# Bias of the output projection added to the residual: by VectorE in 32 pieces, or by accumulating transfers

## The diff under test

The pieces, their buffers, VectorE's additions and the copy of the bias in SBUF go. SyncE's queue now copies a tile of the residual (128 x 2048, 1 MB) from `xn` to `xbo_scr`, DRAM to DRAM, and GpSimd's queue then adds the bias to it with a transfer that reads the bias row for each of the 128 rows and accumulates into DRAM. The eight tiles are handled in heads 3, 7, 8, 10 and 11. GpSimd's loads of the last value weights waited for all pieces; now the first accumulating transfer stands ahead of them in the queue.

```diff
@@ -115,16 +115,10 @@
     return (n + 1) % 3
 
 
-ROUND_OF_PIECE = {7 + i: i for i in range(14)}
 OTHER_X = dict(zip((2, 3, 4, 5, 7, 8, 9, 10), (12, 13, 14, 15, 8, 9, 10, 11)))
 
 
-HEAD_PIECES = {(0, tc): 14 + i for i, tc in enumerate((4, 5, 7, 8, 10, 11, 13, 14, 15))}
-HEAD_PIECES.update({(1 + i // 3, (4, 8, 14)[i % 3]): 23 + i for i in range(9)})
-
-
-def pieces_of(h):
-    return [HEAD_PIECES[h, tc] for tc in range(16) if (h, tc) in HEAD_PIECES]
+TILES_AT = {3: (0,), 7: (1, 2), 8: (3, 4), 10: (5, 6), 11: (7,)}
 
 
 def jobs(h):
...
@@ -540,28 +531,17 @@
                 e.dma_start(out=kbuf[h], in_=k_scr[h]).then_inc(s_kl[h % 2], 16)
                 e.dma_start(out=qbuf[h % 2], in_=q_scr[h]).then_inc(s_ql[h % 2], 16)
 
-            def load_piece(i):
-                if i >= 2:
-                    e.wait_ge(s_xbo[i % 2], 16 * (i // 2))
-                e.dma_start(out=xpiece[i % 2], in_=xn[half(i // 4, 128), half(i % 4, 512)],
-                            ).then_inc(s_xp[i % 2], 16)
-
-            def store_piece(i):
-                e.wait_ge(d_xbo, i + 1)
-                e.dma_start(out=xbo_scr[half(i // 4, 128), half(i % 4, 512)],
-                            in_=xpiece[i % 2]).then_inc(s_xbo[i % 2], 16)
+            def copy_residual(s):
+                if s >= 2:
+                    e.wait_ge(s_xbo[s % 2], 16 * (s // 2))
+                e.dma_start(out=xbo_scr[half(s, 128), :],
+                            in_=xn[half(s, 128), :]).then_inc(s_xp[s % 2], 16)
 
             e.wait_ge(pe_part, 24)
             e.dma_start(out=b1_sb[:], in_=b1b[:]).then_inc(s_late, 16)
-            e.dma_start(out=bo_bc[:], in_=bor.to_broadcast([128, 2048]),
-                        ).then_inc(s_bo, 16)
             for r in range(NQ):
                 if r > 0:
                     store_heads(r - 1)
-                if r + 1 in ROUND_OF_PIECE:
-                    load_piece(ROUND_OF_PIECE[r + 1])
-                if r in ROUND_OF_PIECE:
-                    store_piece(ROUND_OF_PIECE[r])
                 if r == 17:
                     e.wait_ge(s_st[0], 16 * 8)
                     e.wait_ge(s_st[1], 16 * 7)
@@ -569,7 +549,6 @@
                     load_head(0)
                     load_head(1)
             store_heads(NQ - 1)
-            load_piece(14)
             for h in range(14):
                 if 1 <= h < 13:
                     e.wait_ge(s_st[0], 16 * (2 if h < 2 else 11))
@@ -588,12 +567,10 @@
                     e.wait_ge(s_rst, 16 * h)
                     e.dma_start(out=rec, in_=rec_scr.rearrange("a b -> (a b)").unsqueeze(0)
                                 .to_broadcast([128, 1024])).then_inc(s_rec, 16)
-                for i in pieces_of(h):
-                    if i < 31:
-                        load_piece(i + 1)
-                    store_piece(i)
-            e.wait_ge(s_xbo[0], 256)
-            e.wait_ge(s_xbo[1], 256)
+                for s in TILES_AT.get(h, ()):
+                    copy_residual(s)
+            e.wait_ge(s_xbo[0], 64)
+            e.wait_ge(s_xbo[1], 64)
             e.wait_ge(pe_v, 48)
             e.wait_ge(pe_q, 4)
             e.wait_ge(pe_sc, 248)
@@ -686,6 +663,15 @@
                     load_x(OTHER_X[n])
             load(ident_sb[:], ident, s_id)
 
+            def add_bias_rows(h):
+
+                for s in TILES_AT[h]:
+                    e.wait_ge(s_xp[s % 2], 16 * (s // 2 + 1))
+                    e.wait_ge(d_norm, h)
+                    e.dma_start(out=xbo_scr[half(s, 128), :],
+                                in_=bor.to_broadcast([128, 2048]), accum_op=ALU.add,
+                                max_dma_last_dim=8192).then_inc(s_xbo[s % 2], 16)
+
             def bounds(h0, h1, done):
                 e.wait_ge(d_nprod, done)
                 e.tensor_tensor(nrootb[:, 0:h1 - h0], nprodb[:, 0:h1 - h0],
@@ -709,18 +695,20 @@
             for g in range(4):
                 e.wait_ge(d_norm, 1 + g // 2)
                 load(wslab[2 + g], wvc[8 + g], s_wv[g])
-            e.wait_ge(d_xbo, 32)
-            e.wait_ge(s_xbo[0], 256)
-            e.wait_ge(s_xbo[1], 256)
+            add_bias_rows(3)
             for g in range(4):
                 e.wait_ge(d_norm, 4 + g // 2)
                 load(wv3[g], wvc[12 + g], s_wv3[g])
             e.wait_ge(d_norm, 6)
             load(wk[0], wkt[0], s_wk[0])
+            add_bias_rows(7)
+            add_bias_rows(8)
             e.wait_ge(pe_av, 128)
             e.wait_ge(d_norm, 9)
             load(wk[1], wkt[1], s_wk[1])
             load(wq_last[0], wqt[0], s_wq)
+            add_bias_rows(10)
+            add_bias_rows(11)
             e.wait_ge(pe_av, 192)
             e.wait_ge(d_norm, 12)
             for d in range(4):
@@ -1418,9 +1406,6 @@
                         if job_ends(h, j) == tc and kind == "v":
                             v_out(hd, c)
                         if job_ends(h, j) == tc and kind == "k":
-                            if (hd, c) == (15, 0):
-                                a.wait_ge(s_xbo[0], 256)
-                                a.wait_ge(s_xbo[1], 256)
                             k_out(hd, c)
                         if job_ends(h, j) == tc and kind == "q":
                             q_out(hd, c)
@@ -1627,11 +1612,6 @@
 
 
 
-
-            def add_bo(i):
-                v.wait_ge(s_xp[i % 2], 16 * (i // 2 + 1))
-                v.tensor_add(xpiece[i % 2], xpiece[i % 2],
-                             bo_bc[:, half(i % 4, 512)]).then_inc(d_xbo, 1)
 
             def x_sum(own, m, done=True):
                 x = xraw[own]
@@ -1751,10 +1731,6 @@
                     head_max(r - 1, qbank(r - 1, 0))
                 if r == 18:
                     spread_max(0, 8)
-                if r in ROUND_OF_PIECE:
-                    if r == 7:
-                        v.wait_ge(s_bo, 16)
-                    add_bo(ROUND_OF_PIECE[r])
             q_finish(NQ - 1)
             for h in range(16):
                 for tc in range(16):
@@ -1776,8 +1752,6 @@
                         v.wait_ge(a_exp, n + 1)
                         v.drain()
                         v.tensor_add(acc, acc, pbuf[n % 3]).then_inc(d_acc, 1)
-                    if (h, tc) in HEAD_PIECES:
-                        add_bo(HEAD_PIECES[h, tc])
                     if 0 < h < 14 and tc == 5:
                         v.wait_ge(s_den, 16 * h)
                         v.reciprocal(den8, den8).then_inc(d_rec, 1)
```

More of the change, by code:

```diff
@@ L384, in build @@
         ident_sb = sbuf("ident_sb", [128, 128], BF16)
-        xpiece = [xpieces[:, i * 512:(i + 1) * 512] for i in range(2)]
         kbuf = [kbuf2[i % 2] for i in range(15)] + [xpieces[:].bitcast(BF16)]
@@ L445, in build @@
         s_bias, s_late = sem("s_bias"), sem("s_late")
-        s_bo = sem("s_bo")
         s_b2 = sem("s_b2")
@@ L499, in build @@
         d_rec = sem("d_rec")
-        d_xbo, d_r1 = sem("d_xbo"), sem("d_r1")
+        d_r1 = sem("d_r1")
         d_mv1, d_x1bf = sem("d_mv1"), sem("d_x1bf")
```

## What the kernel has to compute

```python
def attn(x):                      # x: 4 x 2048 x 2048, 16 heads of 128
    q = ((x @ Wq.T + bq).reshape(b, s, h, dh)) * cos(rot)
    k = ((x @ Wk.T + bk).reshape(b, s, h, dh)) * sin(rot)
    v = (x @ Wv.T + bv).reshape(b, s, h, dh)
    scores = einsum('bshd,bthd->bhst', q, k) / sqrt(dh) * spiral_weight
    out = einsum('bhst,bthd->bshd', softmax(scores), v)
    return out.reshape(b, s, d) @ Wo.T + bo
x = layernorm(x + attn(x))
x = layernorm(x + gelu(x @ proj1.T + b1) @ proj2.T + b2)
```

## Where the time went without the edit

| | before |
|---|---|
| time, median of 3 runs | 1733.53 us (1732.29 to 1737.31) |
| the profiled execution: its time, its span | 1737.85 us, 1736.3 us |
| spans of the eight cores in it | 1722.9 to 1736.3 us |
| TensorE (PE) busy | 1681.4 us (97%) |
| VectorE (DVE) busy | 1144.2 us (66%) |
| ScalarE (ACT) busy | 757.5 us (44%) |
| packets of the queues, share of 16 DMA engines | software queue 40.9%, hardware queue 12.9% |

### Its profile

How to read it: one execution, slowest core, us unless ns; L and a number is a source line. 1 busy time by engine, 2 the same in 40 slices (tenths; PEclk the granted TensorE clock), 3 DMA queues, 4 the chain that set the end, 5 groups by cost and what they waited for, 6 DMA issues and landing times.

```text
span 1736.3 us, 27300 instructions; the slowest of 8 cores (1722.9 to 1736.3 us)
## 1 busy us (share of the span) xinstructions
PE 1681.4 (97%) x9554; PEld 893.1 (51%) x9554; DVE 1144.2 (66%) x1295; ACT 757.5 (44%) x846; POOL 140.7 (8%) x167
## 2 busy tenths in 40 slices
PE   7999899998999999998999999999999999999997
PEld 3444344443334444443444485766758485766743
DVE  0744465457788888768876785756657575756757
ACT  2054445456678888767234322223131322223124
POOL 2000000110000000011141200000000000000000
PEclk9999999999999999999999999999999999999999
DMA  9999967954433231338453645444454545454454
GB/s 139 166 159 161 175 154 161 206 144 120 122 94 87 62 86 45 79 73 190 102 218 113 154 76 96 81 90 87 84 97 74 98 76 96 78 93 85 86 97 194
DMA packets 61610, 199.68 MB, mean 115 GB/s; under 512 B 9076, under 2 KB 9128, under 8 KB 57768
## 3 DMA queue, kind: packets, MB, share of 16 engines
q0 software_dynamic: 32048, 120.63, 40.9%
q1 hardware_dynamic: 29432, 77.32, 12.9%
HBM read 284.36 MB, written 34.19 MB: 183 GB/s over the span
## 4 chain that ended last, share of the span: by engine, by line
PE 83%; DMA 6%; DVE 4%; ACT 2%; issue 2%; DVEq 2%; POOL 0%; ACTq 0%; SPq 0%; POOLq 0%
PE ps L1158 22%; PE ps L1164 20%; PE ps L858 13%; PE ps L792 7%; PE ps L988 5%; PE ps L1137 5%; PE ps L1053 5%; PE ps L1253 3%; DMA H<-wvc 2%; DMA xpieces<-xn 2%; PE ps L783 1%; DVE X L1778 1%; DMA W<-wvc 1%; ACT X L1404 1%; PE ps L787 1%
## 5 line engine op out<-in xcount | busy, mean ns | idle before, releaser
L1778 DVE TENSOR_TENSOR X<-X 128x1024 f32<-128x1024 f32 x224 | 274.4, 1225 | 87.7 <-ACT X L1404 75.3
L1404 ACT ACTIVATE X<-ps,neg_b 128x1024 bf16<-128x1024 f32 x256 | 284.7, 1114 | 103.5 <-PE ps L1053 96.0
L1479 ACT ACTIVATE ps<-ps 128x512 f32<-128x512 f32 x88 | 51.2, 582 | 300.5 <-PE ps L1164 186.7
L988 PE MATMUL ps<-X,H 128*128 128x512 bf16 x512 | 152.5, 379 | 10.9 <-ACT X L1404 5.5
L1053 PE MATMUL ps<-X 128*128 128x512 bf16 x480 | 142.8, 379 | 0.0
L792 PE MATMUL ps<-W,H 128*128 128x512 bf16 x448 | 134.5, 379 | 5.7 <-DMA W<-wvc 3.1
L858 PE MATMUL ps<-H,W 128*128 128x512 bf16 x560 | 126.9, 379 | 0.0
L1863 DVE TENSOR_TENSOR ps<-ps,H 128x512 f32<-128x512 f32 x88 | 61.5, 699 | 82.7 <-PE ps L1158 66.9
L1869 DVE TENSOR_TENSOR ps<-ps,H 128x1024 f32<-128x1024 f32 x32 | 39.4, 1233 | 97.7 <-PE ps L1158 97.7
L1473 ACT ACTIVATE H<-ps 128x512 f32<-128x512 f32 x88 | 52.4, 595 | 101.9 <-PE ps L1164 80.4
L1881 DVE TENSOR_TENSOR H<-ps,H 128x1024 f32<-128x1024 f32 x56 | 68.6, 1225 | 37.7 <-PE ps L1164 37.5
(11 more groups left out here) (263 smaller groups left out, 3021.1 us busy)
## 6 DMA issues: line engine op xcount, KB each, us to landing
H<-wu POOLq DMA_DIRECT2D x22, 1024.0 KB, 8.2
W<-wpair POOLq DMA_DIRECT2D x21, 1024.0 KB, 11.8
W<-wu POOLq DMA_DIRECT2D x20, 1024.0 KB, 8.2
b_bc<-wu POOLq DMA_DIRECT2D x20, 1024.0 KB, 8.2
H<-xtc POOLq DMA_DIRECT2D x16, 512.0 KB, 15.5
xpieces<-xn SPq DMA_DIRECT2D x32, 256.0 KB, 5.5
xbo_scr<-xpieces SPq DMA_DIRECT2D x32, 256.0 KB, 3.2
H<-xbo_scr SPq DMA_DIRECT2D x8, 1024.0 KB, 6.3
```

The lines of the kernel that those rows point to most:

```text
L988: ins = t.matmul(bank[4 + sc], v_blk(h // 4, tc)[:, half(h % 4, 128)], pbuf[n % 3][:, half(sc, 512)], start=(tc == 0), stop=(tc == 15))
L1404: a.activation(out=pbuf[n % 3], in_=pair[turn(h, tc) % 2], func=AF.Exp, bias=neg_b[:, h:h + 1]).then_inc(a_exp, 1)
L1778: v.tensor_add(acc, acc, pbuf[n % 3]).then_inc(d_acc, 1)
```

## Timing with the edit

Change in run time: +1.8%.

The changed kernel takes 1766.51 us (median of 4 runs, 1763.84 to 1769.51) against 1733.73 us before; the ratio is 1.0183, with a 95% interval of 1.0164 to 1.0202. It is slower by some 32 us. Ratios here compare undisturbed executions only.

What follows compares the result with a forecast made beforehand. TensorE was taken to bound nearly everything, losing time where VectorE is late. From 1733.5 us, 8 us gained (2.5 projections, 5.5 heads) and 1.5 us charged for DMA sharing gave 1727 us, between 1718 and 1738.

Steps and rivals of the forecast that it cites:

- VectorE's additions and its waits for pieces hold TensorE back: First projections and first four heads: 32 additions, some 22 us, and six in-order waits, 21.6 us, leave VectorE, gaining about 8 us.
- 5.5 in the heads: First four heads, 385 to 500 us: of 10.1 us of TensorE time lost, 5.5 us put down to the pieces.
- The term for the projections: First projections: 2.5 us gained, from one TensorE stand of 2.52 us after VectorE waited 4.76 us for a piece.
- queues with slack: Heads 3 to 12: the eight copies and eight accumulating transfers run on queues that have slack.
- nothing needs their result before the output projection: Heads 3 to 12: results of the copies and accumulating transfers are not needed until the output projection.
- I charge 1.5 us for sharing the DMA engines with the denominators' transfers: Heads 3 to 12: new transfers share DMA engines with short denominator transfers VectorE awaits in order; 1.5 us lost.
- the strongest way to the other side: Slow accumulating transfers make denominators about 3 us late in five heads: 15 us lost, 1740 us; slower by over 0.3%: 0.15.
- an average wait for a piece of 256 KB: VectorE's six waits for pieces, 150 to 510 us, average 3.6 us; basis for denominators coming about 3 us late.

## Afterwards

### Why the prediction was wrong

Main cause: the accumulating transfers of two tiles run at once while the next head's softmax denominators make their way through DRAM, from which they come back spread over the partitions for VectorE to invert. Their 4 KB store and load then take 8.9 and 11.3 us instead of about 1.6 us each, VectorE stands at the reciprocal of the denominators for 13 to 14 us in three heads, and TensorE with it. With the copies kept and the accumulating transfers taken out, the kernel ran at 0.9938 of the time before instead of 1.0183, so these transfers cost 42.5 us.

Point by point:

- *VectorE's additions and its waits for pieces hold TensorE back; without them about 8 us are gained, 2.5 in the projections and 5.5 in the heads.* Right in mechanism and roughly in the sum: with the copies alone the kernel gained 10.7 us, with an interval of 6.6 to 15.1. The term for the projections was too small: counted from the first query round, the trace after reaches the first scores of head 0 9.2 us earlier than the trace before, and gains 7 us more by the end of head 3 (one trace of each).
- *The new transfers run on queues with slack and nothing needs their result before the output projection.* The second half is true and beside the point: their own result was not late, they delayed another queue's transfers. Slack as an average was the wrong measure: before, the DMA engines were 0.24 to 0.35 busy from 500 to 770 us, but while the denominators' store and load waited in the changed kernel they were 1.06 and 0.86 busy, and a load of 4 KB took 11.3 us.
- *I charge 1.5 us for sharing the DMA engines with the denominators' transfers.* This is the term that failed: it was worked out from no row, and it measured 42.5 us. The mechanism had been named, as the strongest way to the other side, and even that was too small: 3 us in each of five heads, where the runs show 13 to 14 us in three heads and 1.4 us in one. That price was taken from an average wait for a piece of 256 KB. It should have been taken from the time that the big transfers need. In the trace before, the denominators' load of head 8 was issued at 601.11 us, loads of this kind took 1.6 us, and the reciprocal ran at 605.59: a margin of about 3 us. Loads of 1 MB of weights landed after 8.2 to 11.8 us (medians) in the same profile. Two of them in a row would take some 16 to 24 us by an estimate from these numbers. Started after the inverse of the head before is applied (591.3 us), they are not done when the next denominators are inverted, 14.3 us later.

The Trainium skill's page "DMA: Bandwidth & Descriptors", section "Issuing engines are not separate DMA queues", says that transfers of different issuing engines run on the same 16 DMA engines and interleave. The trace agrees that a queue of its own did not protect SyncE's load of 4 KB: it took 11.3 us beside GpSimd's accumulating transfers.

What makes the wait long was narrowed down by the runs. It is not the copying by itself (no wait is left with the copies alone), though in the change five of the eight accumulating transfers were held until their copy had landed, and so started later. It is not accumulation as such: plain writes of the same bytes cost 22.4 us, about half. It takes no load of keys or queries ahead in SyncE's queue: with the second transfer of each pair left out, a 4 KB store that was issued 2 us after they had landed still took 7.1 us beside one accumulating transfer. It is not the number of transfers alone: spread one to a head, all eight together cost 11.8 us, and the five of them that stood alone in their queue made VectorE wait for nothing. It is how long transfers are in flight past the point where the denominators' load is due: those five landed after 10.3 to 11.0 us each, the first pair of the change 24.4 us after its first issue, and in the pairs of the change the reciprocal ran within 0.3 us of the second one's landing (607.46 against 607.2 us, 646.61 against 646.4, 711.67 against 711.4). With plain writes the same holds in all three heads (595.93 against 595.7 us in the first). With pieces of 2 KB it does not.

What stays open is how a DMA engine divides itself between the two queues. The Trainium skill's page "DMA: Bandwidth & Descriptors", section "Queues, rings and completion order", says that an engine drains a whole packet of descriptors from one ring before it switches to the next. The runs do not settle how large that turn was here: issues of a quarter of the size changed nothing (1.0179 against 1.0183), and pieces of a quarter of the length took the wait from 13-14 to 10-11 us and let the load in 4.7 us before the accumulation had landed. Nor does any run show whether it matters that every transfer of the bias reads one row of 8 KB 128 times.

A smaller part of the loss, which is inside the 42.5 us, comes after each of the three long stalls: TensorE, having stood for 12.4 us in the first, was granted 0.50 of its clock in the next 3 us, and overlapping pairs of matmuls took 1.06 us instead of 0.59.

### What to carry to other kernels

A low DMA share, averaged over a stage, does not make it free to move work from a compute engine to the DMA engines. Look for small dependent transfers that an in-order engine waits on, read their margin from the trace (here 3 us), and compare it with the time for which the new transfers stay in flight together (here 24 us for a pair), not with their bandwidth. If they must run, let each begin right after such a chain and be short enough to land before the next one: single transfers of 11 us did no harm here. Even then there may be little to gain: with one tile to a head the kernel took 1.0006 of the time before.

### What the runs showed of the hardware that was not expected

- A store and a load of 4 KB took 8.9 and 11.3 us beside two accumulating transfers of 1 MB on another queue, with the DMA engines 1.06 and 0.86 busy in the two stretches.
- An accumulating transfer of 1 MB into DRAM, alone in its queue, landed after 10.3 to 11.0 us in the run with one tile per head, but after 14.1 us in head 3 of the changed kernel and after 13.1 to 14.5 us in four of five heads where the second of each pair was left out; writing the same bytes in the heads with a single tile took 5.9 and 8.0 us.
- Cutting the transfers, by rows into four issues or into pieces of 2 KB, gave the small transfers little or no relief (waits of 42.4 and 34.3 us against 42.0 us in the change).
